# Cross-attention with 128-row factor spreading and reordered TensorE work; self-attention weighing four tiles in turn

### What is the reference?

```python
def _L0_xattn_ref(hidden_states, encoder_hidden_states, Wq, Wk, Wv, Wo, gq, gk):
    # B = 64, Sq = 32, Skv = 257, H = 16 heads, D = 128, context width 256
    q = rmsnorm((hidden_states @ Wq).reshape(B, Sq, H, D), gq)
    k = rmsnorm((encoder_hidden_states @ Wk).reshape(B, Skv, H, D), gk)
    v = (encoder_hidden_states @ Wv).reshape(B, Skv, H, D)
    attn = softmax(jnp.einsum('bqhd,bkhd->bhqk', q, k) * scale, axis=-1)
    return jnp.einsum('bhqk,bkhd->bqhd', attn, v).reshape(B, Sq, H * D) @ Wo

def _L0_attn_ref(query, ...):
    # 64 x 32 tokens, 16 heads of width 32; attention within the 32 tokens of each batch element
    attn = softmax(jnp.einsum('gqd,gkd->gqk', q, k) * norm, axis=-1)
    ctx = jnp.einsum('gqk,gkd->gqd', attn, v)
    ...

x = x + _L0_xattn_ref(_layernorm(x), ctx_1024, ...)
x = x + _L0_attn_ref(_layernorm(x), ...)
x = x + _L0_ffn_ref(_layernorm(x), ...)
```

### What was edited?

In cross-attention the arrays that the factor spread contracts over grow from 48 to 128 rows, and those of the last key from 65 to 128 rows (unused rows are zero, or carry a sign of 0). The last key's probabilities are first widened on VectorE and turned by one transpose in place of four; four small operations then place them by head. All eight key units of the next element come ahead of the transposes of the probabilities, and the next element's scores come ahead of this element's values. The second output copy of ScalarE moves to the start of the next element. In self-attention the weighing is collected over four tiles and goes round the four 32-partition groups of the output; GpSimd places two quadrants of the probabilities that VectorE placed before; the loops are unrolled.

```diff
 def attend(...):
-    LAST = 2 * Q + 1
+    FIRST = 8
-        row_parts = mem.sbuf("row_parts", [LAST, C], F32R)
+        row_parts = mem.sbuf("row_parts", [P, C], F32R)
-        prob_parts = mem.sbuf("prob_parts", [LAST, H * Q], F32R)
+        prob_parts = mem.sbuf("prob_parts", [P, H * Q], F32R)
-        spread = mem.sbuf("spread", [Q + H, HG, P], F32R)
-        turned_parts = mem.sbuf("turned_parts", [Q + H, L], F32R)
+        spread = mem.sbuf("spread", [P, HG, P], F32R)
+        turned_parts = mem.sbuf("turned_parts", [P, L], F32R)
...
 # TensorE
                 def one(i, k):
-                    pe.wait_ge(q_lo, 2 * i + k + 1)
-                    ... (the scores of this element)
-                    if within(i, k - 1):
-                        pe.wait_ge(out_copied, CC * (2 * i + k))
-                    turn_factors(2 * i + k + 1, [k_rstd[:, t, :] for t in range(ST)])
+                    b = 2 * i + k
+                    turn_factors(i, k)
                     if within(i, k + 1):
                         keys(i, k + 1, range(0, 1))
+                    if within(i, k - 1):
+                        pe.wait_ge(out_copied, CC * b)
                     pe.wait_ge(turned_lo, b + 2)
                     ... (four spread matmuls)
                     if within(i, k + 1):
-                        keys(i, k + 1, range(1, 5))
+                        keys(i, k + 1, range(1, FIRST))
                     ... (eight transposes of the probabilities)
-                    for g in range(HG):
-                        done = pe.transpose(ps_scores[0][0:LAST, g * P:(g + 1) * P],
-                                            probs[:, g, L:S].to_broadcast([P, LAST]), ident[:, :])
-                    done.then_inc(probs_turned, 1)
+                    pe.wait_ge(last_widened, b + 1)
+                    if within(i, k + 1):
+                        pe.wait_ge(keys_squared, unit(i, k + 1, (FIRST - 1) // 2 * 2 + 1))
+                    pe.transpose(ps_keys[0][:, 0:P], last_wide[:, :],
+                                 ident[:, :]).then_inc(last_prob_turned, 1)
                     if within(i, k + 1):
-                        keys(i, k + 1, range(5, UNITS))
-                    pe.wait_ge(probs_lo, 3 * (2 * i + k) + 3)
+                        keys(i, k + 1, range(FIRST, UNITS))
+                        scores(i, k + 1)
+                    pe.wait_ge(probs_lo, ST * b + ST)
+                    pe.wait_ge(parts_made, HG * b + HG)
                     ... (the values)
 # ScalarE
                 def one(i, k):
+                    if within(i, k - 1):
+                        out_copy(i, k - 1, 1)
+                    act.wait_ge(turned, b + 2)
+                    act.activation(turned_parts[0:H, :].rearrange("h (t p) -> h t p", t=ST),
+                                   ps_scores[0:H, 0:ST, SPARE:SPARE + P], ACT.Copy).then_inc(turned_hi, 1)
 ...
+                    act.wait_ge(last_prob_turned, b + 1)
+                    act.activation(last_signed[:, :], ps_keys[0][:, 0:P], ACT.Copy,
+                                   scale=prob_sign[:, 0:1]).then_inc(last_prob_signed, 1)
+                    squares(i, k + 1, range(FIRST, UNITS))
 ...
+                    out_copy(i, k, 0)
 # VectorE
+                def last_parts(i, k):
+                    dve.wait_ge(last_prob_signed, 2 * i + k + 1)
+                    for g in range(HG):
+                        mine = slice(g * Q, (g + 1) * Q)
+                        dve.scalar_tensor_tensor(prob_parts[mine, g * P:(g + 1) * P],
+                                                 ps_keys[0][mine, 0:P], prob_sign[mine, 1:2],
+                                                 last_signed[mine, :].bitcast(F32), ALU.mult,
+                                                 ALU.add).then_inc(parts_made, 1)
...
 def self_attend(...):
+    TOGETHER = 4
 # TensorE
-                def weigh(i, k, t, half):
-                    ...
-                    for h in range(half * H // 2, (half + 1) * H // 2):
-                        done = pe.matmul(ps_o[quadrant((T * k + t) % 4), h // 4 % 2, h % 4 * P:(h % 4 + 1) * P],
-                                         v_sb[k % 2][:, t, h * D:(h + 1) * D], own[t][:, h, :],
-                                         start=True, stop=True)
+                def weigh(group, quarter):
+                    ...
+                    for h in range(4):
+                        head = 4 * quarter + h
+                        for i in range(TOGETHER):
+                            v = v_sb[(T * group + i // T) % 4]
+                            done = pe.matmul(ps_o[quarter % 2][quadrant(i), h * P:(h + 1) * P],
+                                             v[:, i % T, head * D:(head + 1) * D], own[i][:, head, :],
+                                             start=True, stop=True)
                     done.then_inc(out_ready, 1)
...
                     for t in range(T):
-                        score(i, k, t)
-                        ... (a projection unit, half a weighing, a unit, half a weighing, a unit)
+                        score(n, t)
+                        for u in range(3):
+                            if follows:
+                                unit(n + 1, 3 * t + u)
+                            if group is not None and t == 0 and u < 2:
+                                weigh(group, 2 * u)
+                                weigh(group, 2 * u + 1)
 # GpSimd
+                def place(n, t):
+                    ...
+                    for b in (2, 3):
+                        pool.tensor_copy(own[tile % TOGETHER][quadrant(b), :, quadrant(b)],
+                                         probs_t[quadrant(b), :, :]).then_inc(own_by_pool, 1)
```

More of the change, by code:

```diff
@@ L535, in attend @@
         rows_in = [mem.sbuf(f"rows_in{i}", [P, ST, C]) for i in range(2)]
-        row_in = [mem.sbuf(f"row_in{i}", [LAST, C]) for i in range(2)]
+        row_in = [mem.sbuf(f"row_in{i}", [P, C]) for i in range(2)]
         rows_hl = mem.pair("rows", [P, ST, C])
-        row_parts = mem.sbuf("row_parts", [LAST, C], F32R)
+        row_parts = mem.sbuf("row_parts", [P, C], F32R)
         q_in = [mem.sbuf(f"q_in{i}", [P, CC, H * Q]) for i in range(2)]
@@ L591, in attend @@
         keys_root = mem.sem("keys_root")
+        roles_drawn = mem.sem("roles_drawn")
+        roles_half = mem.sem("roles_half")
+        roles_made = mem.sem("roles_made")
+        parts_cleared = mem.sem("parts_cleared")
+        turned = mem.sem("turned")
         spread_filled = mem.sem("spread_filled")
         spread_made = mem.sem("spread_made")
-        turned = mem.sem("turned")
         turned_hi = mem.sem("turned_hi")
@@ L715, in last_keys, with turn_factors @@
                     done.then_inc(keys_ready, 1)
[L717 to L720, removed]
+                def turn_factors(i, k):
+                    b = 2 * i + k
+                    pe.wait_ge(keys_root, ST * b + ST + 1)
+                    for t in range(ST):
+                        done = pe.transpose(ps_scores[0:H, t, SPARE:SPARE + P], k_rstd[:, t, :], ident[:, :])
                     done.then_inc(turned, 1)
@@ L733, in keys, with scores @@
                         done.then_inc(keys_ready, 1)
-                def one(i, k):
+                def scores(i, k):
                     pe.wait_ge(q_lo, 2 * i + k + 1)
@@ L784, in _ @@
                 keys(0, 0, range(UNITS))
-                turn_factors(0, [last_rstd[:, :]])
+                pe.wait_ge(keys_root, 1)
+                pe.transpose(ps_scores[0:H, HG - 1, SPARE:SPARE + P], last_rstd[:, :],
+                             ident[:, :]).then_inc(turned, 1)
                 pe.wait_ge(spread_made, 1)
@@ L792, in _ @@
                 pe.wait_ge(last_kept, 1)
+                scores(0, 0)
                 by_pairs(pe, one, 1)
@@ L858, in _ @@
                 squares(0, 0, range(UNITS))
-                turned_high(0, P)
+                act.wait_ge(parts_cleared, 2)
+                act.wait_ge(turned, 1)
+                act.activation(turned_parts[0:H, 0:P], ps_scores[0:H, HG - 1, SPARE:SPARE + P],
+                               ACT.Copy).then_inc(turned_hi, 1)
                 act.wait_ge(last_turned, 1)
@@ L930, in one @@
                     scale(i, k, 1)
-                    sums(i, k + 1, range(1, 2))
+                    sums(i, k + 1, range(1, 3))
                     dve.wait_ge(exp_ready, HG * b + HG)
@@ L999, in roots @@
                                        ALU.add).then_inc(keys_var, 1)
-                    pool.wait_ge(turned, 2 * i + k + 1)
+                    if within(i, k - 1):
+                        pool.wait_ge(turned, 2 * i + k)
                     pool.wait_ge(keys_var, done + 1)
@@ L1281, in self_attend @@
         qk_t = [mem.sbuf(f"qk_t{i}", [P, 2 * HG, W]) for i in range(2)]
-        v_sb = [mem.sbuf(f"v_sb{i}", [P, T, M]) for i in range(2)]
+        v_sb = [mem.sbuf(f"v_sb{i}", [P, T, M]) for i in range(4)]
         scores = mem.sbuf("scores", [P, H, Q])
```

(157 more changed lines are left out.)

328 lines of the change are left out of this document (159 added, 169 removed).

### What did one profiled run look like?

One profiled execution on the slowest core, in us unless ns is written; L12 is line 12 of the kernel. 1 busy time (PEld: TensorE's weight loads), 2 busy tenths in 40 slices (PEclk: granted clock), 3 DMA queues, 4 the chain that ended last, 5 costly groups with the idle time before them and its releaser, 6 DMA issues. The chain is left out here.

```text
span 2586.5 us, 43851 instructions
## 1 busy us (share of the span) xinstructions
PE 2435.8 (94%) x14003; PEld 2060.7 (80%) x14003; DVE 1599.5 (62%) x3764; ACT 1203.0 (47%) x2314; POOL 1077.3 (42%) x926
## 2 busy tenths in 40 slices
PE   7999969999999999999999999799998999768997
PEld 5888858888888888888888888688887888557896
DVE  6555546666666666666666666654445565575774
ACT  4333325555555555555555555543332444314664
POOL 3444435555555555555555555300000000023775
PEclk9999989999999999999999999899998999877998
DMA  4343342222222222222222222475541000453665
GB/s 154 115 122 117 110 148 70 77 73 73 84 86 73 73 73 92 79 73 73 82 89 73 73 73 91 124 200 146 137 107 49 1 1 1 159 187 66 114 115 82
DMA packets 211267, 241.74 MB, mean 93 GB/s; under 512 B 10560, under 2 KB 161280, under 8 KB 209920
## 3 DMA queue, kind: packets, MB, share of 16 engines
q1 hardware_dynamic: 200896, 216.73, 26.7%
q0 software_dynamic: 10304, 24.12, 5.4%
HBM read 152.74 MB, written 88.08 MB: 93 GB/s over the span
## 5 line engine op out<-in xcount | busy, mean ns | idle before, releaser
L801 ACT ACTIVATE a_k_sq<-a_ps_keys 128x512 f32<-128x512 f32 x516 | 306.2, 593 | 326.9 <-PE a_ps_keys L23 221.2
L21 PE MATMUL a_ps_keys<-a_wk_hi,a_ctx_t_hi 128*128 128x512 f32 x1024 | 422.6, 413 | 3.8 <-ACT a_k_sq L801 3.8
L23 PE MATMUL a_ps_keys<-a_wk_hi,a_ctx_t_lo 128*128 128x512 f32 x1024 | 405.0, 395 | 0.0
L22 PE MATMUL a_ps_keys<-a_wk_lo,a_ctx_t_hi 128*128 128x512 f32 x1024 | 404.2, 395 | 0.0
L868 DVE TENSOR_REDUCE a_k_ms<-a_k_sq 128x4 f32<-128x512 f32 x512 | 344.1, 682 | 80.2 <-ACT a_k_sq L801 61.0
L1002 POOL TENSOR_TENSOR a_k_rstd<-a_k_var,all_minus_half 128x16 f32<-128x16 f32 x128 | 372.7, 2912 | 14.5 <-PE a_ps_turn L720 4.1
L21 PEld LDWEIGHTS a_ps_keys<-a_wk_hi,a_ctx_t_hi 128*128 128x128 f32 x1024 | 192.9, 188 | 51.0 <-issue 4.1
L23 PEld LDWEIGHTS a_ps_keys<-a_wk_hi,a_ctx_t_lo 128*128 128x128 f32 x1024 | 192.9, 188 | 46.2
L22 PEld LDWEIGHTS a_ps_keys<-a_wk_lo,a_ctx_t_hi 128*128 128x128 f32 x1024 | 193.9, 189 | 37.0
L982 POOL TENSOR_TENSOR a_q_lo<-a_q_in,a_q_hi 128x1024 fp32r<-128x1024 f32 x64 | 160.7, 2511 | 117.5 <-DVE a_q_hi L906 117.5
L998 POOL TENSOR_TENSOR a_k_var<-a_k_ms,all_eps 128x16 f32<-128x16 f32 x128 | 27.5, 215 | 415.0 <-DVE a_k_ms L868 415.0
(11 more groups left out here) (301 smaller groups left out, 6838.4 us busy)
## 6 DMA issues: line engine op xcount, KB each, us to landing
scores_scratch<-q_staged SPq DMA_DIRECT2D x64, 512.0 KB, 4.1
a_q_in<-scores_scratch SPq DMA_DIRECT2D x64, 512.0 KB, 4.1
values_scratch<-kept_x_res SPq DMA_DIRECT2D x64, 512.0 KB, 2.9
ahead_u_in<-values_scratch SPq DMA_DIRECT2D x64, 512.0 KB, 5.2
a_ctx_t_in<-in_ctx_t SPq DMA_DIRECT2D x64, 258.0 KB, 4.2
a_rows_in<-in_ctx_rows SPq DMA_DIRECT2D x64, 256.0 KB
all_raw<-in_experts SPq DMA_DIRECT2D x8, 1473.5 KB, 7.0
q_x_in<-in_x SPq DMA_DIRECT2D x8, 512.0 KB, 5.6
```

The lines of the kernel that those rows point to most:

```text
L21: pe.matmul(out, left_hi, right_hi, start=first, stop=False)
L22: pe.matmul(out, left_hi, right_lo, start=False, stop=False)
L23: return pe.matmul(out, left_lo, right_hi, start=False, stop=last)
L801: act.activation(k_sq[place][:, :], ps_keys[place][:, :], ACT.Square, scale=float(P) ** -0.5).then_inc(keys_squared, 1)
```

### How long did it take before?

| | |
|---|---|
| time, median of 3 | 2589.96 us (2589.66 to 2590.01) |
| profiled execution, its own time | 2588.24 us |
| its span | 2586.5 us |
| mean granted TensorE clock | 0.969 |
| TensorE busy | 2435.8 us (94%) |
| VectorE busy | 1599.5 us (62%) |
| ScalarE busy | 1203.0 us (47%) |
| GpSimd busy | 1077.3 us (42%) |

### What was predicted before the run?

TensorE was taken to set the time in both changed stages. From 2590 us, cross-attention's -6 us and self-attention's -37 us were summed to about 2546 us, range 2515 to 2575 us.

### Faster or slower?

The kernel now needs 5.8% more time.

The changed kernel takes 2742.15 us (median of 4, 2740.96 to 2743.32) against 2589.99 us in the same runs: 1.058 times the time before, 95% interval 1.0566 to 1.0602. It is slower by 152 us, where 44 us less was forecast.

What follows compares the result with a forecast made beforehand.

Steps and rivals of the forecast that it cites:

- a gain of 6 us: Cross-attention, 64 batch elements: work removed less new waits nets about -0.1 us each, -6 us in all.
- Self-attention gains about 37 us: Self-attention weighing: round four column groups, 62 us become about 20 us; less waits that come out, -37 us.
- TensorE loses about 0.57 us of work an element in cross-attention: Cross-attention: three last-key transposes go, at most 0.32 us; the spread on 128 rows takes some 0.25 us less.
- The two new waits: Cross-attention: about 0.2 us before the spread (ScalarE's output copy), about 0.3 us before the values (four small products).
- only what leaves TensorE, or newly makes it wait, counts: Both changed stages: TensorE sets the time, its matmuls following one another with almost no gap.
- The strongest way to be slower: Column groups do not overlap and cross-attention's new waits exceed what leaves it by 0.2 us each: about 2603 us; slower 0.07.

### Why was the prediction wrong?

Self-attention gained 41 us, as forecast; cross-attention lost 198 us, where a gain of 6 us was forecast. The main cause of the loss: the change moved VectorE's three operations on the context rows onto the path from the factor spread to the softmax, and put three more key units ahead of the transposes of the probabilities, units which hang on sums of squares that stand behind that softmax in VectorE's queue. With the row work alone moved in the same way, and nothing else changed, the old kernel went from 2589 to 2718 us, 129 us more (the wait, 1.55 us, came ahead of key unit 4, for which ScalarE does a square only behind the first exponentials); with it moved off the path in the changed kernel, GpSimd's part of it included, the time fell from 2742 to 2615 us. The second part is the place of the sums: the sum of key unit 3 set ahead of the normalisation brought the changed kernel alone to 2664 us, and both together to 2576 us.

Point by point:

- *Self-attention gains about 37 us because the four column groups overlap.* Right: weighing went from 0.121 to 0.030 us a record, the stage from 263.7 to 222.9 us, and with the new self-attention alone the kernel took 2547.8 us against 2589.4. The Trainium skill, in "TensorE: Matmul & The Clock Gate", Part 3 (packing small matmuls), says that matmuls at different 32-by-32 tile positions of the array run concurrently, the column position being where the 32 output partitions start; the trace agrees, four times as many records in 1.95 us as before in 1.94.
- *TensorE loses about 0.57 us of work an element in cross-attention (three transposes, a faster spread).* Right: from start to next start the last key's transposes went from 0.36 to 0.03 us, and the spread with the matmul ahead of it from 0.99 to 0.75. The whole period without what is lost ahead of key units 5 and 7 is 23.1 us less 1.9 and 1.5, 19.7 us, against 20.1 before.
- *The two new waits are one before the spread and one before the values, 0.5 us together.* They were smaller: no idle before the spread, and 0.20 us before the values.
- *In both stages only what leaves TensorE, or newly makes it wait, counts; so 0.1 us less an element* (0.07 by its own terms; and 2590 - 6 - 37 is 2547, not 2546). The rule is sound, and the step that failed is the list of new waits: 0.5 us an element were counted, and 3.4 us that are not on the list came ahead of key units 5 and 7. The list was made from what the diff adds and from a moved copy on ScalarE, and left out VectorE's row operations, which moved too. Before the change they ran while TensorE computed the scores; behind the turned factors they stand between the spread and the scaling of the scores, which began 3.7 us after the spread in place of 1.4. The last of them, now on 128 partitions, lasts 1.62 us beside GpSimd's operation and 0.48 us without it.
- *The three key units that now come ahead of the transposes got no term.* Each unit needs the square of the unit two before, and that the sum of the one two before again. VectorE does the sums of units 1 and 2 only behind the scaling, and that of unit 3 only behind the normalisation, so units 5 and 7 wait for the very softmax that they should hide. Eight ahead are still better than five here: with five the kernel took 2891 us, as a wait of 3.84 us then came in front of the transposes in one piece and the granted clock stayed at 0.50 for 5.4 us behind it.
- *The strongest way to be slower was named as column groups that don't overlap plus larger new waits, 2603 us.* Not that way: the groups overlapped, and the loss came from a queue that the prediction had not walked through.

The slack was there to be read before. In an element of the old kernel the four scalings of the probabilities run from 918.48 to 919.62, and the eight transposes of them begin in the midst of that, without idle:

```profile
918.48 1.14 DVE L936 TENSOR_SCALAR a_probs<-a_probs,a_share 128x257 f32<-128x257 f32 x4
...
919.04 1.41 PE L761 MATMUL a_ps_turn<-all_ident,a_probs 128*128 128x128 f32 x8
```

These eight take 1.24 us to the next start (920.28), against 0.88 us in the changed kernel, where the probabilities lie ready long before. So the probabilities came just as they were used, and a delay of the softmax had to be paid 64 times. (The 4.6 us that the transposes waited in the whole run are one wait, in the last element, which has no next key units; they say nothing on the slack of the others.)

What stays open: with both edits, cross-attention is still longer than before by 29 us (its output projection starts at 1717.8 us against 1688.7). A wait of 1.16 us ahead of the values, 74 us over 64 elements, is more than that; by the trace it comes from the new place of the row work, but no run shows it, and the new order of scores, values and key units may have a part in it. A place that costs nothing was not tried.

### What carries over to other kernels?

When a diff reorders one engine, walk through one period of every other engine's queue: for each operation that moved, ask what it hid behind before, and what in its new place stands behind it. Work issued ahead to fill a wait fills it only if nothing that it depends on is queued behind the thing waited for, so follow the ring of buffers (here unit, square, sum) through all its engines. And a chain whose end just meets its consumer has no slack: a microsecond in front of it costs a microsecond each time round (here the scaling began 1.8 us later and the period grew by 2.05 us).

### What did the runs show of the hardware?

- Some VectorE operations that overlapped one of GpSimd lasted past its end. The row operation with two inputs in SBUF took 1.62 us, ending 0.28 us after GpSimd's 1.29 us one, and 0.48 us without it. The Trainium skill, "SBUF — State Buffer", section "Who interferes with whom", says that a VectorE instruction with two SBUF inputs contends with a GpSimd instruction that reads SBUF, and that what they share is an exclusive lock; the trace agrees for this operation.
- Two operations with one input were held as well: the cast of the queries took 1.67 us, ending 0.55 us after GpSimd's 1.52 us one, and 0.69 us otherwise; the 128x2 operation that releases the exponentials took 0.95 us, ending 0.03 us after GpSimd's 2.51 us one, and 0.17 us in the last element before the change, with GpSimd idle. A sum of squares inside that 2.51 us operation took its usual 0.68 us.
- The granted clock of TensorE fell to 0.51 (1.2 GHz) for 3.4 us in one element of the changed kernel after a wait of 1.77 us and stayed at 1.00 in another after one of 1.73 us; after a wait of 3.84 us, with five key units ahead, it was at 0.50 for 5.4 us in the element shown.
- Four matmuls of 256 columns contracting 48 rows took 0.66 us from start to the next unit's start, the same four on 128 rows 0.54 us (902.62 to 903.16 in another element of the trace after). Why is not shown.
